# Fourteen pairs of up/gate chunks by seven block products in place of eight

**Profile.** The page is one execution under the profiler, slowest core; times in us unless marked ns, Lnnn a source line. Parts: engine busy times, 40 slices in busy tenths (PEclk is TensorE's granted clock), DMA queues, the critical chain, the costliest instruction groups (busy, mean ns, idle before and its releaser), DMA issues.

```text
span 2255.5 us, 39420 instructions; the slowest of 8 cores (2250.3 to 2255.5 us)
## 1 busy us (share of the span) xinstructions
PE 2177.1 (97%) x14530; PEld 1189.1 (53%) x14776; DVE 1042.0 (46%) x1500; ACT 1311.6 (58%) x1525; POOL 267.6 (12%) x342
## 2 busy tenths in 40 slices
PE   5999999999999999999999999999999999999996
PEld 4766776667766644544444444444444444444443
DVE  5635555555555448544444544444443213232335
ACT  5624444444444443766666666666766666666684
POOL 2031111111110330000000000000000000000020
PEclk9999999999999999999999999999999999999998
DMA  9689998889887576887888788788775455655587
GB/s 316 199 278 287 287 289 277 281 273 295 297 286 246 170 249 193 251 246 231 244 230 255 234 243 244 228 247 235 239 228 152 133 155 142 165 147 160 151 236 258
DMA packets 101164, 523.07 MB, mean 232 GB/s; under 512 B 11264, under 2 KB 11264, under 8 KB 63600
## 3 DMA queue, kind: packets, MB, share of 16 engines
q1 hardware_dynamic: 61920, 348.15, 51.3%
q0 software_dynamic: 39056, 172.38, 24.3%
HBM read 503.71 MB, written 16.78 MB: 231 GB/s over the span
## 4 chain that ended last, share of the span: by engine, by line
PE 89%; DVE 4%; issue 2%; DMA 2%; ACT 2%; DVEq 0%; ACTq 0%; POOL 0%; POOLq 0%; SPq 0%
PE R L1372 38%; PE R L1428 16%; PE R L1180 15%; PE R L1195 10%; PE R L1269 3%; PE R L1287 3%; PE R L1256 2%; DMA fs<-DownR 1%; DMA x1t<-xs 1%; DVE bst L867 1%; PE R L1208 1%; ACT G_b L1124 1%; PE R L1160 1%; DVE x L861 0%; DVE x L863 0%
## 5 line engine op out<-in xcount | busy, mean ns | idle before, releaser
L1372 PE MATMUL R<-h_T,tt 128*128 128x512 bf16 x3888 | 852.7, 379 | 4.2
L1372 PEld LDWEIGHTS R<-h_T,tt 128*128 128x128 bf16 x3968 | 388.1, 98 | 467.7
L1038 ACT ACTIVATE strip<-R 128x512 bf16<-128x512 f32 (+3 forms) x384 | 183.0, 489 | 385.1 <-DVE R L729 290.0
L1195 PE MATMUL R<-wv,arena_a 128*128 128x128 bf16 x4096 | 257.8, 220 | 4.5 <-DVE Vb L686 1.6
L1180 PE MATMUL R<-arena_a,wk 128*128 128x512 bf16 x991 | 243.4, 380 | 8.5 <-DVE Kb L681 3.6
L1195 PEld LDWEIGHTS R<-wv,arena_a 128*128 128x128 bf16 x4096 | 242.9, 98 | 15.7 <-issue 3.8
L1062 ACT ACTIVATE tt<-fs,s_up 128x1024 bf16<-128x1024 f32 x124 | 141.4, 1140 | 136.7 <-PE R L1372 136.7
L824 DVE TENSOR_TENSOR tt<-tt,G_b 128x1024 bf16<-128x1024 bf16 x124 | 85.9, 693 | 178.7 <-ACT G_b L1065 178.7
L598 POOL DMA_DIRECT2D fs<-GateL x122 | 64.7, 530 | 791.5 <-ACT strip L1065 684.0
L1180 PEld LDWEIGHTS R<-arena_a,wk 128*128 128x128 bf16 x1024 | 97.8, 98 | 100.8 <-issue 9.8
L824 DVE TENSOR_TENSOR tt<-tt,strip 128x1024 bf16<-128x1024 bf16 x124 | 85.9, 692 | 140.1 <-ACT strip L1065 140.1
(11 more groups left out here) (212 smaller groups left out, 2638.5 us busy)
## 6 DMA issues: line engine op xcount, KB each, us to landing
arena_x<-DownR SPq DMA_DIRECT2D x64, 1024.0 KB, 9.9
fs<-GateL POOLq DMA_DIRECT2D x124, 512.0 KB, 8.2
fs<-UpL SPq DMA_DIRECT2D x124, 512.0 KB, 5.8
arena_x<-UpL SPq DMA_DIRECT2D x34, 1024.0 KB, 8.1
arena_x<-GateL SPq DMA_DIRECT2D x34, 1024.0 KB, 8.1
abx<-UpL SPq DMA_DIRECT2D x32, 1024.0 KB, 9.0
abx<-GateL SPq DMA_DIRECT2D x32, 1024.0 KB, 8.9
fs<-DownR SPq DMA_DIRECT2D x64, 512.0 KB, 4.9
```

What stands on the lines that cost most here:

```text
L1038: s.activation(pst[e % 4][:, 0:nt * 128], bank[e % 3][:, 0:nt * 128], AF.Exp).then_inc(sx, 1)
L1195: ins = t.matmul(bank_of(n)[:, (c % 4) * 128:(c % 4 + 1) * 128], h_Tv[:, dc, c * 128:(c + 1) * 128], wv[h % 2][:, dc * 128:(dc + 1) * 128] ...
L1372: ins = t.matmul(reg[ec % 2][:, t0:t1], w_t[:, dc * 128:(dc + 1) * 128], h2_Tv[:, dc, t0:t1], start=(dc == 0 and t0 % 512 == 0), stop=(dc ...
```

**Old kernel.**

- time, median of 3 runs: 2260.74 us
- the profiled execution: 2257.04 us
- its span, slowest core: 2255.5 us
- TensorE (PE) busy: 2177.1 us, 97%
- ScalarE (ACT) busy: 1311.6 us, 58%
- VectorE (DVE) busy: 1042.0 us, 46%
- GpSimd (POOL) busy: 267.6 us, 12%
- chain that ended last: up/gate matmuls (L1372): 38% of the span
- chain that ended last: down matmuls (L1428): 16% of the span

**Task.**

```python
h = x + layernorm(attention(layernorm(x)))          # 16 heads, causal
def ternary_quant(w):                               # W_up, W_gate: (8192, 2048), W_down: (2048, 8192)
    scale = mean(abs(w)) + 1e-8
    return clip(round(w / scale), -1, 1) * scale
up, gate = einsum('bsd,ed->bse', ln, wu), einsum('bsd,ed->bse', ln, wg)   # ln = layernorm(h)
hidden = silu(up) * gate
out = h + layernorm(einsum('bse,de->bsd', hidden, wd))
```

**Patch.** Chunks 2 to 29 are taken in 14 pairs, each with an up phase and a gate phase (28 phases q). In a phase the weight of two chunks is a matrix of 2 by 2 blocks (two chunks by two halves of the contraction) and the input h2_T one of 2 by 2 (two halves of the contraction by two halves of the tokens). Winograd's form of Strassen's scheme takes seven block products of 8 matmuls each, four sums of weight blocks (s1, s2, s4 on VectorE, s3 on GpSimd), four sums of input blocks (made once, h_cmb), and sums of results: the last three products accumulate in PSUM on banks of earlier ones, one bank is copied out by ScalarE, and five block sums are made by VectorE in float32. Silu and hidden product go by halves of 512 tokens. One DownR tile is summed per pair; the other 50 follow in chunks 30 to 55. The later chunks keep the plain form. The diff, cut to its core:

```diff
+    NPAIR = 14
+    ECS = 2 + 2 * NPAIR
+    NPH = 2 * NPAIR
+    h_cmb = [at(arena_d_h, f"h_cmb{i}", (128, 4 * TQ), BF16, delta=4 * i * D) for i in range(3)] + \
+            [at(arena_x_h, "h_cmb3", (128, 4 * TQ), BF16, delta=8 * D)]
+    cmb = [[at(arena_n_h, f"cmbU{i}", (128, hD), BF16, delta=2 * i * hD) for i in range(4)],
+           [at(arena_d_h, f"cmbG{i}", (128, hD), BF16, delta=12 * D + 2 * i * hD) for i in range(4)]]
+    m_s1 = at(strip1_h, "m_s1", (128, 512), F32)
+    m_u2 = at(tdn1_h, "m_u2", (128, 512), F32)
+    m_u3 = at(tdn2_h, "m_u3", (128, 512), F32)
+    m_c22 = at(arena_a_h, "m_c22", (128, 512), F32, delta=2 * 30 * TQ)
+    silu_b = at(arena_a_h, "silu_b", (128, TQ), BF16, delta=2 * 31 * TQ)
...
+        n = EC - NPAIR
+        if ec < ECS:
+            return range((ec - 2) // 2, (ec - 2) // 2 + 1) if ec >= 2 and ec % 2 == 0 else range(0)
+        e, m = ec - ECS, 56 - ECS
+        return range(NPAIR + e * n // m, NPAIR + (e + 1) * n // m) if e < m else range(0)
+
+    def plain(ec):
+
+        return ec if ec <= 2 else ec - 2 * NPAIR
+
+    def m_src(m):
+
+        q, j = divmod(m, 4)
+        ec = 2 + 2 * (q // 2) + (j < 2)
+        return (UpL, GateL)[q % 2][ec][:, (j % 2) * hD:(j % 2 + 1) * hD]
+
+    def m_tern(q, j):
+
+        t = (tUp, tGt)[q % 2][j < 2]
+        return t[:, (j % 2) * hD:(j % 2 + 1) * hD]
...
+                    for m in range(4 * (ec - 2) + 4, 4 * (ec - 2) + 12, 2):
+                        if m < 4 * NPH:
+                            sy.wait_ge(sg, 8 + m - 3)
+                            sy.dma_start(out=fs_[m % 4], in_=m_src(m)).then_inc(fr_x[m % 4], 16)
...
+            def cmb3(q):
+                g.wait_ge(ta, 8 + 4 * q + 3)
+                if q >= 2:
+                    g.wait_ge(mp, 7 * (q - 1))
+                else:
+                    g.wait_ge(uu, 2 * q + 2)
+                    g.wait_ge(gg, 2 * q + 2)
+                g.tensor_tensor(cmb[q % 2][2], m_tern(q, 2), m_tern(q, 0), ALU.subtract).then_inc(mc3, 1)
+
+            ld_m(1)
+            ld_m(3)
+            for q in range(NPH):
+                ld_m(4 * q + 5)
+                cmb3(q)
+                ld_m(4 * q + 7)
...
+            def cmb_m(q, i):
+
+                a21, a22, a11, a12 = [m_tern(q, j) for j in range(4)]
+                dst = cmb[q % 2]
+                if q >= 2:
+                    v.wait_ge(mp, 7 * (q - 1))
+                else:
+                    v.wait_ge(uu, 2 * q + 2)
+                    v.wait_ge(gg, 2 * q + 2)
+                v.wait_ge(ta, 8 + 4 * q + (2, 3, 4)[i])
+                if i > 0:
+                    v.wait_ge(mc, 3 * q + i)
+                in0, in1, op, k = ((a21, a22, ALU.add, 0), (dst[0], a11, ALU.subtract, 1),
+                                   (a12, dst[1], ALU.subtract, 3))[i]
+                v.tensor_tensor(dst[k], in0, in1, op).then_inc(mc, 1)
+
+            def h_half(kh, th):
+                return h2_Tv[:, 8 * kh:8 * kh + 8, 512 * th:512 * th + 512]
+
+            def cmb_h(i):
+
+                b11, b12, b21, b22 = h_half(0, 0), h_half(0, 1), h_half(1, 0), h_half(1, 1)
+                t = [h_cmb[k].rearrange("p (c t) -> p c t", c=8) for k in range(4)]
+                in0, in1 = ((b12, b11), (b22, t[0]), (b22, b12), (b21, t[1]))[i]
+                if i < 3:
+                    v.wait_ge(x2_s[i], 16 * len(range(i, QT, 3)))
+                if i in (1, 3):
+                    v.wait_ge(ht, i)
+                v.tensor_tensor(t[i], in0, in1, ALU.subtract).then_inc(ht, 1)
+
+            for j in range(2):
+                add_m(0, j)
+            v.wait_ge(b_ev[0], QT)
+            v.wait_ge(b_ev[1], QT)
+            cmb_h(0)
+            add_m(0, 2)
+            add_m(0, 3)
+            cmb_h(1)
+            for i in range(3):
+                cmb_m(0, i)
...
+            def sum_m(q, i):
+
+                b = 4 * (q % 2)
+                v.wait_ge(mp, 7 * q + (2, 3, 4, 6, 7)[i])
+                v.wait_ge(mu, 5 * q + (0, 1, 2, 1, 1)[i])
+                if i == 0:
+                    v.wait_ge(ms, q + 1)
+                    if q > 0:
+                        v.wait_ge(mu, 5 * q)
+                if i == 2 and q > 0:
+                    v.wait_ge(*((mi, 4 * (q // 2) + 2) if q % 2 else (mh, 4 * (q // 2))))
+                dst, in0, in1 = ((m_u2, bank[b + 1], m_s1), (m_u3, bank[b + 2], m_u2), (m_c22, bank[b + 3], m_u3),
+                                 (bank[b + 3], bank[b + 3], m_u2), (bank[b + 2], bank[b + 2], m_u2))[i]
+                v.tensor_tensor(dst, in0, in1, ALU.add).then_inc(mu, 1)
+
+            def hid_m(q, i):
+
+                ec = q + 1
+                gate, f, th = ((bank[4], 0, 0), (m_c22, 1, 1), (bank[7], 0, 1), (bank[6], 1, 0))[i]
+                v.wait_ge(mi, 4 * (q // 2) + i + 1)
+                if i == 0:
+                    v.wait_ge(mp, 7 * q + 5)
+                else:
+                    v.wait_ge(mu, 5 * q + i + 2)
+                v.scalar_tensor_tensor(hid[ec + f][:, 512 * th:512 * th + 512], gate, s_gate[:, 1:2],
+                                       (silu_t, silu_b)[f][:, 512 * th:512 * th + 512],
+                                       ALU.mult, ALU.mult).then_inc(mh, 1)
+
+            def phase_v(q):
+
+                nxt = q + 1 < NPH
+                if q > 0:
+                    sum_m(q - 1, 4)
+                    if q % 2 == 0:
+                        hid_m(q - 1, 3)
+                if nxt:
+                    add_m(q + 1, 0)
+                elif q + 1 == NPH:
+                    add_signs(ECS, (0,))
+                sum_m(q, 0)
+                sum_m(q, 1)
+                if nxt:
+                    add_m(q + 1, 1)
+                else:
+                    add_signs(ECS, (1,))
+                sum_m(q, 2)
+                if nxt:
+                    cmb_m(q + 1, 0)
+                if q % 2 == 0:
+                    absum_d(q + 2)
+                if q % 2:
+                    hid_m(q, 0)
+                    hid_m(q, 1)
+                if nxt:
+                    add_m(q + 1, 2)
+                    cmb_m(q + 1, 1)
+                    add_m(q + 1, 3)
+                    cmb_m(q + 1, 2)
+                sum_m(q, 3)
+                if q % 2:
+                    hid_m(q, 2)
...
+                if ec < 2:
+                    cmb_h(2 + ec)
...
+            def sign_m(q, j):
+
+                m = 4 * q + j
+                n = 8 + m
+                s.wait_ge(fr_x[m % 4], 16 * (m // 4 + 1))
+                if q >= 2:
+                    s.wait_ge(mp, 7 * (q - 1))
+                sc = (s_up, s_gate)[q % 2]
+                s.activation(m_tern(q, j), fs_[m % 4], AF.Sign, bias=sc[:, 5:6])
+                s.wait_ge(ta, n - 1)
+                s.activation(qm_sign[n % 2][:, 0:hD], fs_[m % 4], AF.Sign, bias=sc[:, 6:7]).then_inc(sg, 1)
+
+            def copy_m(q):
+                s.wait_ge(mp, 7 * q + 1)
+                if q > 0:
+                    s.wait_ge(mu, 5 * (q - 1) + 1)
+                s.activation(m_s1, bank[4 * (q % 2)], AF.Identity).then_inc(ms, 1)
+
+            def silu_m(q, i):
+
+                up, f, th = ((bank[0], 0, 0), (m_c22, 1, 1), (bank[3], 0, 1), (bank[2], 1, 0))[i]
+                if i == 0:
+                    s.wait_ge(mp, 7 * q + 5)
+                    if q > 0:
+                        s.wait_ge(mh, 4 * (q // 2))
+                    else:
+                        s.wait_ge(hd, 2)
+                else:
+                    s.wait_ge(mu, 5 * q + i + 2)
+                s.activation((silu_t, silu_b)[f][:, 512 * th:512 * th + 512], up, AF.Silu,
+                             scale=s_up[:, 1:2]).then_inc(mi, 1)
+
+            def phase_s(q):
+                if q % 2:
+                    silu_m(q - 1, 2)
+                nxt = q + 1 < NPH
+                if nxt:
+                    sign_m(q + 1, 0)
+                else:
+                    signs(ECS, (0,))
+                if q % 2:
+                    silu_m(q - 1, 3)
+                copy_m(q)
+                if nxt:
+                    for j in (1, 2, 3):
+                        sign_m(q + 1, j)
+                else:
+                    signs(ECS, (1,))
+                if q % 2 == 0:
+                    silu_m(q, 0)
+                    silu_m(q, 1)
...
+            def prod_m(w, b, h_ap, first):
+                for k in range(8):
+                    ins = t.matmul(bank[b], w[:, k * 128:(k + 1) * 128], h_ap[:, k, :], start=(first and k == 0),
+                                   stop=(k == 7), skip_group_check=True)
+                ins.then_inc(mp, 1)
+
+            hb = [[h2_Tv[:, 8 * kh:8 * kh + 8, 512 * th:512 * th + 512] for th in (0, 1)] for kh in (0, 1)]
+            hc = [h_cmb[k].rearrange("p (c t) -> p c t", c=8) for k in range(4)]
+            for q in range(NPH):
+                b = 4 * (q % 2)
+                a21, a22, a11, a12 = [m_tern(q, j) for j in range(4)]
+                s1, s2, s3, s4 = cmb[q % 2]
+                t.wait_ge(ta, 8 + 4 * q + 3)
```

(154 more changed lines are left out.)

**Effect.** The kernel now needs 0.91% more time.

The kernel with the change takes 2280.0 to 2282.1 us where the kernel before takes 2259.1 to 2260.7: 1.0091 times as long, with a 95% interval of 1.0068 to 1.0114. It is slower by some 20 us where 35 us less were forecast.

A forecast was written before the change was run, and what follows sets the result against it. TensorE was taken to set the time in the up/gate stage, with VectorE and ScalarE just under it. 2260.7 - 48.4 saved + 11 for ScalarE-VectorE coupling + 3 for late transfers gave 2226 us, range 2211 to 2248.

The forecast's parts named there:

- TensorE's saving: Up/gate pairs: 112 matmuls in place of 128, 24.18 us a pair for 27.64, saving 48.4 us over fourteen pairs.
- VectorE's work: In each phase of a pair: weight adds, sums, hidden halves and half a reduction fill 10.5 us of 12.09.
- The handing back and forth between ScalarE and VectorE: In the pairs: late block sum, silu, signs and copy delay TensorE 0.8 us each second phase, 11 us in all.
- The packed reductions in chunks 30 to 55: 50 DownR reductions in 26 chunks ask for 298 GB/s, just fit by 320, with 3 us added for late transfers.
- The slow case that the forecast named: Pairs: ScalarE and VectorE in series, 15 us a phase, 81 us; packed chunks 21 us more, 2314 us; slower: chance 0.04.

**Why the prediction was wrong.**

The forecast was 2226 us, 35 less; the kernel became 20 us slower. The main cause of the measured outcome: GpSimd's one weight sum of four holds up VectorE, whose work together with its waits for ScalarE had come to set the length of a pair of chunks. While that sum of 2.6 us runs, a VectorE add of the same phase takes 2.61 us instead of 0.69, 1.92 us more in each of the two phases of a pair. With that one sum moved to VectorE and nothing else changed, the kernel took 2242.7 to 2244.3 us, 0.6% faster than before the change (0.9939, 0.9916 to 0.9962), and a pair 25.99 us instead of 28.52; with the sum on VectorE and unrelated work of the same size on GpSimd it took 2284.7 to 2288.4 us.

Point by point:

- TensorE's saving, 16 matmuls a pair at 216 ns and 48.4 us in all, was right: with GpSimd's sum moved to VectorE and one ScalarE instruction moved ahead of another (told below) a pair takes 24.15 us where 24.18 was worked out.
- VectorE's work was put at 10.5 us of a phase of 12.09, by durations that VectorE has when GpSimd does not work beside it. This step failed. VectorE was busy 216.85 us in nine pairs, which is 12.05 us a phase and leaves nothing of TensorE's 12.09 for its waits. What the forecast left out is the price of the GpSimd sum on VectorE: it counted the sum as taken off VectorE, at nothing, and it cost 1.92 us there where doing it there costs 0.69. Moving the sum to VectorE gave back 2.53 us a pair, 35 us in fourteen pairs.
- The handing back and forth between ScalarE and VectorE was named rightly but mis-sized. VectorE's fourth block sum of the up phase comes late, ScalarE's silu waits for it, the next signs and the copy come behind that silu, and so a later block sum frees its PSUM bank too late for TensorE: 0.8 us a pair was forecast. Without GpSimd's sum a pair still takes 1.8 us more than TensorE needs (25.99 against 24.18), and with the first sign taken ahead of that silu as well, this is gone too (24.15; the kernel then took 2217.93 us in a single timing). So it was forecast at 11 us in all and is 25. With the sign moved and the sum left on GpSimd a pair took 26.49 us and the kernel 2248.6 to 2253.7 us.
- The packed reductions in chunks 30 to 55 were forecast to just fit, with 3 us for late transfers. They move 296 to 306 GB/s, about the 298 worked out, at a DMA share of 0.96 to 0.97, and TensorE stays fully busy: they cost nothing that the trace shows.
- The step from the pairs to the plain chunks was not in the sum. TensorE stands 5.5 us there and then runs 4.3 us at the lower of its two clocks, 1.2 GHz, which makes 7.7 us. No run removed this step; its price is read from the trace alone.

Together: 48.4 us saved, 60.8 lost in the pairs (35 and 25), 7.7 at their end and about 2 in the ramp make 22 us more, in the stage where the trace shows 402.2 us before and 424.4 after. That the time stayed within 2%, to which the forecast gave a chance of 0.81, is luck: the saving came in whole, and losses of 70.6 us where 14 were forecast swallowed it. The slow case that the forecast named, ScalarE and VectorE in series at 15 us a phase, came near the measured 14.26 us, but that series makes up less than half of what a pair lost.

**What to carry to other kernels.**

Work that is given to GpSimd to relieve VectorE has to be charged to VectorE where both run at the same time on two inputs in SBUF, as here: a sum of 0.69 us on VectorE cost it 1.92 us when GpSimd did it. Before a change takes work from the engine that sets the time, the next engine's whole list for the new, shorter period has to be added up with such collisions, and its order against the engine it trades results with gone through: moving one sign ahead of a silu that waits gave back 2.0 us a pair. Where a new form hands over to an old one, look at which buffers the last step of the new one still holds: here two weight tiles, and TensorE stood 5.5 us.

**What the runs showed of the hardware.**

Which of the two engines is held goes by which starts first. A VectorE sum that started 0.04 us ahead of GpSimd's took its plain 0.69 us, and GpSimd's sum 2.63 us; where GpSimd started 0.03 us ahead, it took 2.12 us and VectorE's sum 2.64. The VectorE instruction that starts behind GpSimd's ended 0.55 to 0.56 us after it, a little less than its own length, whether it had started 0.03 us behind (2.64 us long) or 0.58 us behind (2.61 us long): that is not slower running but standing until GpSimd is through. The Trainium skill, "SBUF — State Buffer", section "Who interferes with whom", says that a VectorE instruction with two inputs in SBUF contends with a GpSimd instruction that reads SBUF, for ports that one of them holds as an exclusive lock, and that the order of issue decides which of them blocks. This case's traces agree, with the 2.61 and 2.64 us of above. The Trainium skill, "Perfetto Trace Analysis", section "Optimizing Scalar/DVE Operations", warns that shifting work between GpSimd and VectorE might not help; here it cost 2.5 us a pair.

TensorE's granted clock fell to 0.50 for 4.3 us, 1.2 GHz of 2.4, right behind a stand of 5.5 us, in the change and alike in the run with the sum on VectorE and the sign ahead of the silu, while the many waits of up to 1.6 us inside the pairs of the change left it at 1.00.
